# Loads of every stage issued in the block in front of it, and normalisations by statistics instructions, in a six-stage kernel

**Profile.** How to read it: one execution, slowest core, us unless ns; L and a number is a source line. 1 busy time by engine, 2 the same in 40 slices (tenths; PEclk the granted TensorE clock), 3 DMA queues, 4 the chain that set the end, 5 groups by cost and what they waited for, 6 DMA issues and landing times. The chain is left out here.

```text
span 2345.2 us, 52600 instructions
## 1 busy us (share of the span) xinstructions
PE 1991.8 (85%) x21576; PEld 1527.4 (65%) x21576; DVE 1434.0 (61%) x4023; ACT 1005.6 (43%) x1914; POOL 921.9 (39%) x668
## 2 busy tenths in 40 slices
PE   3998999999952333899999999999999998676998
PEld 2998998989942222466666666666666665474665
DVE  4778778787744223566666666666666665444444
ACT  1334344343310111366666666666666665211221
POOL 2768677677601226233443333443333440030000
PEclk7898998999965565799999999999999999767999
DMA  6215061060002114555545555545455540002000
GB/s 175 79 56 170 2 194 33 30 197 2 1 1 91 41 32 115 131 138 142 138 120 122 122 137 142 140 117 123 122 138 142 139 102 2 18 2 61 1 1 19
DMA packets 118800, 207.32 MB, mean 88 GB/s; under 512 B 12672, under 2 KB 77216, under 8 KB 118560
## 3 DMA queue, kind: packets, MB, share of 16 engines
q1 hardware_dynamic: 117536, 201.86, 33.5%
q0 software_dynamic: 1024, 2.10, 0.4%
HBM read 117.82 MB, written 4.26 MB: 52 GB/s over the span
## 5 line engine op out<-in xcount | busy, mean ns | idle before, releaser
L1166 DVE CUSTOM_DVE_ANT_0 ma_masked_scores<-ma_scores,ma_mask_bias 128x512 bf16<-128x512 f32 (+1 forms) x1024 | 558.6, 573 | 345.3 <-PE ma_scores L1087 342.2
L1234 ACT ACTIVATE ma_eT<-ma_scoresT 128x512 f32<-128x512 f32 (+1 forms) x832 | 480.9, 596 | 169.5 <-PE ma_scoresT L1106 147.3
L1106 PEld LDWEIGHTS ma_scoresT<-ma_q_blocks,ma_k_stack 99*128 99x128 bf16 (+1 forms) x3328 | 259.3, 99 | 177.6 <-issue 21.4
L1087 PE MATMUL ma_scores<-ma_k_stack,ma_q_blocks 96*128 96x512 bf16 (+1 forms) x1024 | 338.9, 342 | 11.2 <-DMA ma_k_stack<-ma_k_parts 3.7
L1106 PE MATMUL ma_scoresT<-ma_q_blocks,ma_k_stack 99*128 99x128 bf16 (+1 forms) x3328 | 322.7, 219 | 0.0
L1104 PE MATMUL ma_scoresT<-ma_eyes,ma_mask_bias 128*128 128x512 bf16 (+1 forms) x832 | 316.5, 380 | 0.0
L513 PE MATMUL sa_scores<-sa_qT,sa_ctxT 128*128 128x64 f32 x2496 | 294.9, 280 | 10.2 <-DMA sa_ctxT<-in_ctxT 9.5
L513 PEld LDWEIGHTS sa_scores<-sa_qT,sa_ctxT 128*128 128x128 f32 x2496 | 293.1, 198 | 11.0 <-issue 9.8
L1033 POOL CAST ma_k_parts<-ma_k_rest 128x1601 bf16<-128x1601 f32 x32 | 48.6, 1517 | 554.6 <-DVE ma_k_rest L1156 554.6
L1117 PE MATMUL ma_sums<-ma_eT,ma_v 128*17 128x128 f32 x6656 | 219.4, 274 | 0.0
L1042 POOL TENSOR_SCALAR ma_mask_bias<-ma_mask_raw 128x1601 bf16<-128x1601 int32 x32 | 180.3, 5634 | 65.3 <-PE ma_scoresT L1106 63.1
(11 more groups left out here) (284 smaller groups left out, 3043.7 us busy)
## 6 DMA issues: line engine op xcount, KB each, us to landing
ma_k_stack<-ma_k_parts SPq DMA_DIRECT2D x384, 200.1 KB
sa_ctxT<-in_ctxT SPq DMA_DIRECT2D x32, 800.5 KB, 7.0
ma_ctxT<-in_ctxT SPq DMA_DIRECT2D x32, 800.5 KB
ma_mask_raw<-in_mask SPq DMA_DIRECT2D x64, 400.2 KB, 6.6
sa_pn<-in_ctx SPq DMA_DIRECT2D x32, 768.0 KB
ma_q_stack<-ma_k_stack SPq DMA_DIRECT2D x12, 256.0 KB, 6.0
tm_w<-in_ew SPq DMA_DIRECT2D x24, 128.0 KB, 2.5
cm_wi<-in_wi SPq DMA_DIRECT2D x1, 2048.0 KB, 8.7
```

Of the source, the lines that this page charges most:

```text
L1087: nc.tensor.matmul(S1[r % 2][:, 0:w], Q[k][0:ROWS, 4 * a + j, :], KS[k][0:ROWS, 4 * a + j, o:o + w], start=True, stop=True).then_inc(score ...
L1106: last = nc.tensor.matmul(out[0:h, 128 * j:128 * j + 128], KS[kb][0:ROWS + 3, 4 * av + j, 128 * ch:128 * ch + h], Q[kb][0:ROWS + 3, 4 * av ...
L1166: nc.vector.tensor_tensor_reduce(out=masked[r % 2][:, 0:w], in0=S1[r % 2][:, 0:w], in1=mb[k][:, o:o + w], scale=1.0, scalar=-3e38, op0=ALU ...
L1234: nc.scalar.activation(ET[g % NE][0:h, :], S2[g % 3][0:h, :], ACT.Exp).then_inc(exped, 1)
```

**Timings so far.**

| | us |
|---|---|
| median of 3 runs | 2350.3 (2349.22 to 2352.44) |
| profiled execution: its time, its span | 2347.0, 2345.2 |
| PE busy, DVE busy, ACT busy, GpSimd busy | 1991.8, 1434.0, 1005.6, 921.9 |
| granted TensorE clock, mean | 0.898 of full |

**Task.**

```python
x = x + slot_attention(_layernorm(x), ctx_1024, ...)      # three rounds of attention and a GRU per batch
x = x + linear_attention(_layernorm(x), ...)
x = x + capacity_moe(_layernorm(x), ...)                  # 8 experts, top 1; normalises its input once more
x = x + masked_attention(_layernorm(x), ctx_1024, mask, ...)
x = x + retention(_layernorm(x), ...)
x = x + top2_moe(_layernorm(x), ...)                      # 8 experts and a shared one

def _layer_norm(x, g, b, eps=1e-05):
    mu = x.mean(-1, keepdims=True)
    var = ((x - mu) ** 2).mean(-1, keepdims=True)
    return (x - mu) * jax.lax.rsqrt(var + eps) * g + b
```

**Change tried.** The slot attention's buffers are made before the setup, and its first loads, turned keys in front of rows, are issued in the setup block. The other stages hand their loads to their normalisation's block as `fetch`; the capacity stage zeroes its tiles in front of that block and issues the zero fill before the weights. The normalisation takes bn_stats and bn_aggr on each tile; the scaling is shared by DVE (two of four tiles) and ACT (the other two).

```diff
+def norm_dve(nc, dve, link, X, XN, n, s):
+    for k in range(2):
+        for t in range(HALF * k, HALF * k + HALF):
+            last = nc.vector.bn_stats(out=n.bn[:, t, :], in_=X[:, t, :])
+        link(last)
+        for t in range(HALF * k, HALF * k + HALF):
+            last = nc.vector.bn_aggr(out=n.mv[:, t, :], in_=n.bn[:, t, :])
+        link(last)
+        h = slice(HALF * k, HALF * k + HALF)
+        nc.vector.tensor_scalar(n.var[:, h], n.mv[:, h, 1], 1e-5, None, ALU.add).then_inc(s.variance, 1)
+    for k in range(2):
+        h = slice(HALF * k, HALF * k + HALF)
+        dve.wait_ge(s.rstd, k + 1)
+        nc.vector.scalar_tensor_tensor(out=n.shift[:, h], in0=n.mv[:, h, 0], scalar=-1.0, in1=n.rstd[:, h], op0=ALU.mult, op1=ALU.mult).then_inc(s.shift, 1)
+        for q in (2 * k, 2 * k + 1):
+            for t in (4 * q, 4 * q + 1):
+                last = nc.vector.tensor_scalar(XN[:, t, :], X[:, t, :], n.mv[:, t, 0:1], n.rstd[:, t:t + 1], ALU.subtract, ALU.mult)
+            last.then_inc(s.normed_dve, 1)
...
+def norm_act(nc, act, X, XN, n, s):
+    for k in range(2):
+        act.wait_ge(s.shift, k + 1)
+        for q in (2 * k, 2 * k + 1):
+            for t in (4 * q + 2, 4 * q + 3):
+                last = nc.scalar.activation(XN[:, t, :], X[:, t, :], ACT.Identity, bias=n.shift[:, t:t + 1], scale=n.rstd[:, t:t + 1])
+            last.then_inc(s.normed_act, 1)
...
 def setup_stage(nc, c, p, keys):
...
                 sp.dma_start(wpb[:, :], p["wp_row"].partition_broadcast(128)).then_inc(loaded, 16)
+                for l in range(4):
+                    sp.wait_ge(keys.zeroed, l + 1)
+                    keys.load_turned(sp, l, l)
+                    keys.load_rows(sp, l, l)
                 sp.wait_ge(x_loaded, 16)
...
             def _(dve):
                 link = Chain(dve, own)
+                keys.clear(dve)
                 dve.wait_ge(loaded, 16 * (len(loads) + 1))
...
 def capacity_moe_stage
+        def fetch(sp):
+            sp.dma_start(gw[:, :], p["gateT0"]).then_inc(loaded, 16)
+            sp.dma_start(ln[:, :], p["ln_cols"]).then_inc(loaded, 16)
+            sp.wait_ge(zero, 2)
+            sp.dma_start(slots_dram[0:TRASH, :].rearrange("(t p) d -> p t d", p=128), TK[:, :, :]).then_inc(zeroed, 16)
+            sp.dma_start(eout_dram[TRASH:TRASH + 128, :], zrow[:, :]).then_inc(zeroed, 16)
+            sp.dma_start(wi[:, :, :], p["wi"].rearrange("e h i -> h e i")).then_inc(w_loaded, 16)
+            sp.dma_start(wo[:, :, :, :], p["wo"].rearrange("e (j i) h -> i e j h", i=128)).then_inc(w_loaded, 16)
+
+        nc.gpsimd.memset(TK[:, :, :], 0.0).then_inc(zero, 1)
+        nc.gpsimd.memset(zrow[:, :], 0.0).then_inc(zero, 1)
+        norm_block(nc, c, "n2", fetch)
...
 def top2_moe_stage
+        def fetch(sp):
+            sp.dma_start(gw[:, :], p["gate1"]).then_inc(g_loaded, 16)
+            for e in range(N):
+                src = [p[n][e] for n in ("ew1", "ew2", "ew3")] if e < X8 else [p[n] for n in ("sw1", "sw2", "sw3")]
+                sp.dma_start(w1[:, e, :], src[0]).then_inc(w_loaded, 16)
+                sp.dma_start(w2[:, e, :], src[1]).then_inc(w_loaded, 16)
+                sp.dma_start(w3[:, e, :, :], src[2].rearrange("(j i) d -> i j d", i=128)).then_inc(w_loaded, 16)
+
+        norm_block(nc, c, "n5", fetch)
...
```

More of the change, by code:

```diff
@@ L73, in __init__ @@
     def __init__(self, m):
-        self.centred, self.squared, self.variance = m.sem("ln_centred"), m.sem("ln_squared"), m.sem("ln_variance")
-        self.rstd, self.normed, self.transposed = m.sem("ln_rstd"), m.sem("ln_normed"), m.sem("ln_transposed")
+        self.variance, self.rstd, self.shift = m.sem("ln_variance"), m.sem("ln_rstd"), m.sem("ln_shift")
+        self.normed_dve, self.normed_act, self.transposed = m.sem("ln_normed_dve"), m.sem("ln_normed_act"), m.sem("ln_transposed")
         self.xnt_dve, self.xnt_act = m.sem("ln_xnt_dve"), m.sem("ln_xnt_act")
-HALVES = [slice(0, T // 2), slice(T // 2, T)]
@@ L82, in norm_dve @@
[L82 to L93, removed]
@@ L96, in norm_act, with __init__ @@
[L96 to L105, removed]
+class NormTiles:
+    def __init__(self, m):
+        self.bn, self.mv = m.sb("bn", [128, T, 6]), m.sb("mean_var", [128, T, 2])
+        self.var, self.rstd, self.shift = m.sb("var", [128, T]), m.sb("rstd", [128, T]), m.sb("shift", [128, T])
@@ new lines @@
+HALF = T // 2
+def norm_dve(nc, dve, link, X, XN, n, s):
[16 more added lines that the diff above has]
+            last.then_inc(s.normed_dve, 1)
@@ new lines, in norm_pool @@
+def norm_pool(nc, pool, half, n, s):
+    for k in range(2):
+        h = slice(HALF * k, HALF * k + HALF)
+        pool.wait_ge(s.variance, k + 1)
+        nc.gpsimd.tensor_tensor(n.rstd[:, h], n.var[:, h], half[:, h], ALU.pow).then_inc(s.rstd, 1)
+def norm_act(nc, act, X, XN, n, s):
+    for k in range(2):
+        act.wait_ge(s.shift, k + 1)
[3 more added lines that the diff above has]
+            last.then_inc(s.normed_act, 1)
@@ L108, in transpose_pe @@
 def transpose_pe(nc, pe, XN, banks, ident, s):
     for q in range(T // 4):
-        pe.wait_ge(s.normed, q // 2 + 1)
+        pe.wait_ge(s.normed_dve, q + 1)
+        pe.wait_ge(s.normed_act, q + 1)
         for j in range(4):
@@ L126, in transpose_out_act, with norm_block @@
         nc.scalar.activation(XNT[:, 512 * q:512 * q + 512], banks[q][:, :], ACT.Copy).then_inc(s.xnt_act, 1)
-def norm_block(nc, c, tag, eps=1e-5, x_out=False):
+def norm_block(nc, c, tag, fetch):
     with ExitStack() as ctx:
         m = Memory(nc, ctx, tag)
-        work, st = m.sb("work", [128, T, D]), m.sb("stats", [128, 5, T])
+        n = NormTiles(m)
         banks = [m.ps(f"bank{q}") for q in range(T // 4)]
@@ L136, in norm_block, with _ @@
         with nc.Block() as block:
+            @block.sync
+            def _(sp):
+                fetch(sp)
             @block.vector
             def _(dve):
-                norm_dve(nc, dve, Chain(dve, own), c.X, c.XN, work, st, s, eps)
+                norm_dve(nc, dve, Chain(dve, own), c.X, c.XN, n, s)
                 transpose_out_dve(nc, dve, c.XNT, banks, s)
@@ L143, in _ @@
             def _(act):
-                norm_act(nc, act, c.XN, work, s)
+                norm_act(nc, act, c.X, c.XN, n, s)
                 transpose_out_act(nc, act, c.XNT, banks, s)
@@ L148, in _ @@
             def _(pool):
-                norm_pool(nc, pool, st, c.half, s)
+                norm_pool(nc, pool, c.half, n, s)
             @block.tensor
@@ L157, with setup_stage @@
     pass
-def setup_stage(nc, c, p):
+def setup_stage(nc, c, p, keys):
     with ExitStack() as ctx:
@@ L211, in _, with __init__, clear, load_turned @@
                 nc.tensor.matmul(wc_ps[:, 0:384], wv[:, :], wih[:, :], start=True, stop=True).then_inc(folded, 1)
-def slot_attention_stage(nc, c, ctx_dram, ctxT_dram):
+class SlotKeys:
+    def __init__(self, nc, m, ctx_dram, ctxT_dram):
+        self.nc, self.ctx_dram, self.ctxT_dram = nc, ctx_dram, ctxT_dram
+        self.pn = [[m.sb(f"pn{l}{b}", [128, NC_, D + 1]) for b in range(2)] for l in range(4)]
+        self.pT = [[m.sb(f"ctxT{l}{b}", [128, NC_ * 128]) for b in range(2)] for l in range(4)]
+        self.rows_loaded = [[m.sem(f"ctx_loaded{l}{b}") for b in range(2)] for l in range(4)]
+        self.turned_loaded = [m.sem(f"ctxT_loaded{l}") for l in range(4)]
+        self.zeroed = m.sem("zeroed")
+    def clear(self, dve):
+        for l in range(4):
+            for b in range(2):
+                self.nc.vector.memset(self.pT[l][b][:, M:NC_ * 128], 0.0)
+                last = self.nc.vector.memset(self.pn[l][b][:, FULL, 0:D], 0.0)
+            last.then_inc(self.zeroed, 1)
+    def load_turned(self, sp, p, l):
+        for b in range(2):
+            sp.dma_start(self.pT[l][b][:, 0:M], self.ctxT_dram[2 * p + b, :, :]).then_inc(self.turned_loaded[l], 16)
+    def load_rows(self, sp, p, l):
+        for b in range(2):
+            rows = self.ctx_dram[2 * p + b, :, :]
+            sp.dma_start(self.pn[l][b][:, 0:FULL, 0:D], rows[0:128 * FULL, :].rearrange("(c p) d -> p c d", p=128)).then_inc(self.rows_loaded[l][b], 16)
+            sp.dma_start(self.pn[l][b][0:TAIL, FULL, 0:D], rows[128 * FULL:M, :]).then_inc(self.rows_loaded[l][b], 16)
+def slot_attention_stage(nc, c, keys):
     R, L, NB = 3, 4, 2
@@ L222, in slot_attention_stage @@
         m = Memory(nc, ctx, "sa")
-        pn = [[m.sb(f"pn{l}{b}", [128, NC_, D + 1]) for b in range(NB)] for l in range(L)]
-        pT = [[m.sb(f"ctxT{l}{b}", [128, NC_ * 128]) for b in range(NB)] for l in range(L)]
+        pn, pT, rows_loaded, turned_loaded = keys.pn, keys.pT, keys.rows_loaded, keys.turned_loaded
         e = [[m.sb(f"e{l}{b}", [128, NC_, S]) for b in range(NB)] for l in range(L)]
@@ L245, in slot_attention_stage @@
             "gates", "rz", "n_in", "n_out", "slots_new"))
-        rows_loaded = [[m.sem(f"ctx_loaded{l}{b}") for b in range(NB)] for l in range(L)]
```

(78 more changed lines are left out.)

**Effect.** Faster: a run takes 1.8% less time than it did.

The change makes the kernel faster: median 2306.53 us (2305.33 to 2308.52, 4 runs) against 2349.93 us for the kernel before on the same chip, ratio 0.9820 with a 95% interval of 0.9808 to 0.9831, so 43.4 us or 1.8% less, where the forecast was 37 us. The profiled execution took 2305.45 us, its span is 2303.7 us, against 2345.2 us before.

| stretch, from its first DVE instruction to the next one | before us | after us | difference |
|---|---|---|---|
| setup, n0 and slot attention (from 0) | 662.10 | 682.19 | +20.09 |
| n1 and linear attention | 43.77 | 38.53 | -5.24 |
| n2 and capacity experts | 165.03 | 134.07 | -30.96 |
| n3 and masked attention | 1115.61 | 1109.44 | -6.17 |
| n4 and retention | 127.62 | 118.60 | -9.02 |

A forecast was written before the change was run, and what follows sets the result against it. A chain of blocks, each ended by its slowest engine, so head waits and block lengths count in full. From 2350.3 us, +11 -14 -19 -2 -7.5 -8 = -39.5, rounded to -37: 2313 us, 8 in 10 between 2299 and 2332.

The forecast's parts named there:

- Issue in the setup block holds everything behind it: Setup and first stage: 34 us of load issue moves into the setup block, scores start +15 later, net +11 us.
- the length of the issue: Setup block: the first stage's loads take 34 us to issue, so setup ends near 43 us instead of 14.5.
- the give-back: First stage: all keys are there when scores start, so the first steps give back about 4 us.
- Normalisations: Tile statistics and a last pass shared with ACT take some 3.5 us off each; four count in full: -14 us.
- Capacity stage: -19 with n2: Capacity stage's normalisation starts near 721 instead of 740.29, zero fill first in queue and earlier: -19 us, shorter n2 included.
- Linear attention -2: Linear attention stage, under the loads: 2 us less.
- masked attention 0: Masked attention stage: nothing gained, because GpSimd's masks last to 914.6 us.
- Retention -7.5: Retention stage: 7.5 us of its 9.62 us wait goes.
- Top-2 experts -8: Last experts follow the logits at 2135.5 instead of starting at 2144.89, some 2 us lost on first gates: -8 us.
- The strongest way to a slower kernel: Statistics instructions at 0.3 us each (+18 over six normalisations), setup +18, fill saving only 10: 2359 us; slower 0.04.

**Why the prediction was right, and where it was not.**

The forecast was 2313 us (2299 to 2332) from 2350.3, faster with a chance of 0.93; the kernel takes 2306.5. The direction and the mechanism were right. That the total lies so near is in part luck, as two errors of about 10 us cancelled.

The main cause: the kernel is a chain of blocks closed by barriers (n0 to n5 are the blocks of the normalisations in front of the six stages), and the change removes waits for loads at the heads of five blocks and shortens seven normalisations, while it makes one block, the setup, wait 33.4 us for the queue. The runs give the parts. With the first stage's loads put back in that stage the kernel took 2282.6 us: the setup's part of the change costs 23.9 us (22.9 between the profiled executions). With the old normalisation put back it took 2326.9 us: the statistics instructions bring 20.4 us (22.4 between the profiled executions, about 2.5 of them from slower matmuls). By subtraction, the loads of the five later stages bring 42 us by the profiled executions (41.5 + 22.9 - 22.4) and 47 by the medians (43.4 + 23.9 - 20.4).

Point by point:

- **Issue in the setup block holds everything behind it.** Right, and too small. The forecast had the setup end near 43 us, the scores at 59 (its own terms, 43 + 13.8 + 4, give 60.8) and 4 us given back, +11 in all. The setup ended at 48.6, the scores started at 64.03 instead of 44.30, and the first normalisation behind the stage came 20.09 us later. This is the term that was most off. Two steps of it failed. The first is the length of the issue, 34 us, carried over from the kernel before, where the rows went first into an empty queue (35.3 us there; 34.6 with the loads put back at the stage's head). With turned keys in front it took 39.4 us: the tails of the first two batches' rows, a load of 32 KB each, held the queue 4.72 and 3.73 us, where they held it 0.76 and 2.95 at the stage's head. The second is the give-back. There was no wait to give back: before, too, only the first scoring waited for keys, and the second started 0.37 us behind its query. And the wait had hidden work: ACT squared the first batch's rows at 36.60 while the scores waited until 44.30; after, at 63.87, with the scoring. So the second scoring comes 16.5 us behind the first instead of 15.3. Rows of the kernel before:

```profile
36.60 1.59 ACT L344 ACTIVATE sa_ctx_sq<-sa_pn 128x1664 f32<-128x1664 f32 x1 [1.48 <-DMA sa_pn<-in_ctx]
...
59.62 11.35 PE L513 MATMUL sa_scores<-sa_qT,sa_ctxT 128*128 128x64 f32 x52 [0.37 <-ACT sa_qT L355]
```

- **Normalisations: 3.5 us less each, four of them counted in full, -14.** Right: the four (n1, the capacity stage's, n3, n4) are shorter by 3.36, 3.29, 3.40 and 3.37, -13.4 in all. A tile's statistics were put at 0.2 us and measured 0.21; the aggregate at 0.1, measured 0.08. The Trainium skill, page "VectorE: DVE Perf Modes", section "The TRN2 errata", gives VectorE 58 cycles and, without a faster mode, one per element at 0.96 GHz for one operation from SBUF to SBUF, an estimate of 0.19 us for 128 elements. It adds that this is too low for a single operation, whose fixed part was measured at about 150 cycles, an estimate of 0.29 us. This trace agrees with the second: the record of a single statistics instruction is 0.28 us, and eight in a row pass at 0.21 us each.
- **Capacity stage: -19 with n2.** Right in kind, under-sized: the stage's own normalisation came 23.1 us sooner behind n2's start. With the loads put back in the stage's own block but the fill kept in front of the weights, that normalisation came 19.2 us behind n2's start, against 34.4 before and 11.4 after. So the order brought 11.8 us and the earlier place 7.9; the forecast named both but did not price them apart. The stage was a further 4.6 us shorter, 4.0 of them TensorE's, whose gate matmuls took 4.77 us instead of 7.00 and whose first experts 1.97 instead of 3.75. The forecast had no term for that.
- **Linear attention -2, masked attention 0.** -1.9 and, beside the normalisation, -2.8. GpSimd's masks took 29 us before and after, as forecast, and kept most of what the queries gained from counting. But they had not been the last to end in their block: the next block's first matmul came 2.1 us behind them before and 0.35 us after, so 1.7 us of waiting behind the masks went too. The twelve copies of the queries, whose last was issued at 907.91 and which land 3.7 to 8.3 us after their issue, fit that wait; the trace does not name it. The rest of the 2.8 us was not taken apart.
- **Retention -7.5.** The wait went by 8.2, but the stage behind it took 2.6 us more, mainly because the score matmuls took 13.53 us instead of 8.59 (granted clock 0.61 of full over that stretch, that is part of it at 1.2 GHz, against 1.00 before). With these loads and the last stage's put back the kernel took 2328.3 us, 21.7 more, with the scores at 15.17 us: the earlier loads are not what made them slow.
- **Top-2 experts -8.** The expert matmuls started 7.8 us sooner relative to the gate matmuls, and those 1.8 us sooner relative to n5's start. More was not to be had there, since the 28 issues hold the block of n5 for some 3 us. The whole stretch is 10.2 us shorter.

The errors cancelled: the head cost 9 us more than said, the later stages gave some 11 us more (capacity 8.7, masked attention 2.8 and the last experts 2.2 more, the retention 1.9 less). The strongest way to a slower kernel, statistics instructions at 0.3 us each, did not happen.

What stays open: why the retention's scores ran at the slower rate in every variant (13.4 to 15.2 us) and not in the kernel before (8.59). No run took that apart.

**What to carry to other kernels.**

- Moving a load into the block in front is free only as far as that block's other engines work longer than the queue issues; beyond that, the barrier passes the issue time on to everything. Here eight loads in pieces of 6.4 KB took 4.6 us to issue and held no barrier (the next block started 1.5 us later, on a small load that landed later). With the loads of the rows, in pieces of 512 B, among them, the queue took 39.4 us and the kernel lost 24.
- Where a wait hangs on a store behind larger loads in the same queue, try the order first: it brought 11.8 of the 19.7 us here.
- Count a start that runs ahead of its other inputs by where its stage ends. With only the rows' loads put back in the first stage, the first scoring came 10.3 us sooner than with all of that stage's loads put back, and the stage ended 5.0 us sooner.
- A difference of 2 to 5 us between two such kernels can be TensorE's rate in a stage that the edit did not touch: the capacity stage's first expert matmuls took 1.97 us in two of the six changed kernels and 3.75 in the four others.

**What the runs showed of the hardware.**

**The granted clock in the records does not always go with the matmuls.** Windows of the kernel after, then of the run with only the row loads put back in the first stage (PEclk is the granted clock as a share of 2.4 GHz, so 0.50 is 1.2 GHz):

```profile
core 0: us, PE busy (x) PEld busy (x) DVE busy (x) ACT busy (x) POOL busy (x), PEclk, DMA share, GB/s
...
15.00:30.00 15.00, 0.00 (x0) 0.00 (x0) 0.30 (x1) 0.00 (x0) 0.00 (x0) 1.00 1.14 328
30.00:45.00 15.00, 0.00 (x0) 0.00 (x0) 0.00 (x0) 0.00 (x0) 0.00 (x0) 1.00 1.09 352
...
60.00:75.00 15.00, 12.67 (x57) 12.08 (x57) 8.04 (x11) 5.81 (x7) 6.64 (x6) 1.00 0.00 0
```

```profile
30.00:45.00 15.00, 11.83 (x53) 11.35 (x53) 6.23 (x8) 5.22 (x5) 4.71 (x3) 0.50 1.19 294
```

After, the records show full clock from 60 to 75 us, and in the other run half clock from 30 to 45; the same 52 score matmuls take 11.36 us in both, where at the full rate they take 5.92. Here the clock is better read from the length of a known matmul group. The Trainium skill, page "TensorE: Matmul & The Clock Gate", section "Seeing it yourself", says that the clock's trace events have been seen to be unreliable; this trace agrees.

**How long the queue is held by one transfer depends on what is in front of it.** The tail of 32 KB behind a batch's rows took 0.76 us to issue when the queue had been idle, 2.2 to 3.0 us when only rows stood in front of it, and 3.5 to 4.7 us when turned keys did too, while the transfers ran at 328 to 352 GB/s in the kernel after. The capacity stage's zero fill of 1 MB, issued in the same block both times, shows it by the order: 10.77 us to issue behind 4 MB of weights in the kernel before, 0.38 us in front of them in the run with that stage's loads put back in the new order. So it is not a fixed cost of the instruction. That what counts is the backlog of transfers, by bytes or by pieces, fits these numbers; no run separates the two.
